# Starting the first expert of a mixture-of-experts layer on half of its tokens, with its first weight split beforehand

**Trace summary.** How to read it: one execution, slowest core, us unless ns; L and a number is a source line. 1 busy time by engine, 2 the same in 40 slices (tenths; PEclk the granted TensorE clock), 3 DMA queues, 4 the chain that set the end, 5 groups by cost and what they waited for, 6 DMA issues and landing times. The chain is left out here.

```text
span 2686.0 us, 41531 instructions
## 1 busy us (share of the span) xinstructions
PE 2300.6 (86%) x14220; PEld 1662.8 (62%) x14220; DVE 1591.0 (59%) x2975; ACT 1081.7 (40%) x2624; POOL 1370.3 (51%) x1506
## 2 busy tenths in 40 slices
PE   6826999999985999999979998599989354899996
PEld 5713666666662555555635554499976354799996
DVE  7797999999984111111111106566668685577786
ACT  5134555555541010110100001455549454676773
POOL 1066777777713767677556665011110761465654
PEclk9997999999997999999989998799999556899998
DMA  3046888888845666666569994100003442333310
GB/s 123 3 142 228 311 306 311 299 314 305 288 142 190 213 200 218 197 201 216 154 213 302 302 296 124 48 0 0 0 0 99 127 148 57 82 91 78 76 50 3
DMA packets 231438, 433.49 MB, mean 161 GB/s; under 512 B 39427, under 2 KB 190421, under 8 KB 226023
## 3 DMA queue, kind: packets, MB, share of 16 engines
q1 hardware_dynamic: 168856, 231.09, 26.6%
q0 software_dynamic: 55408, 135.05, 17.0%
q10 hardware_dynamic: 7008, 65.21, 6.3%
HBM read 329.94 MB, written 108.14 MB: 163 GB/s over the span
## 5 line engine op out<-in xcount | busy, mean ns | idle before, releaser
L861 POOL DMA_INDIRECT e_row_ring<-table,row_source x620 | 594.0, 958 | 266.4 <-issue 226.9
L1416 POOL DMA_INDIRECT e_row_ring<-table,row_source x360 | 345.1, 959 | 229.1 <-issue 188.0
L965 PE MATMUL ps<-e_counts,x 128*128 128x512 f16 (+1 forms) x1372 | 398.5, 372 | 12.4 <-DMA e_counts<-counts 11.8
L1538 PE MATMUL ps<-e_counts,x 128*128 128x512 f16 (+1 forms) x1568 | 390.8, 374 | 19.5 <-DMA e_counts<-counts 17.6
L805 ACT CAST e_staging<-ps 128x392 f16<-128x392 f32 x640 | 307.8, 487 | 245.2 <-PE ps L956 223.1
L899 DVE TENSOR_TENSOR e_hot_hi<-digits,ps 128x1568 f16<-128x1568 f16 x160 | 284.6, 1779 | 0.0
L956 PEld LDWEIGHTS ps<-e_hot_hi,e_hot_lo 128*128 128x128 f16 x1280 | 178.3, 145 | 138.1 <-ACT e_staging L805 25.8
L965 PE MATMUL ps<-e_counts,agg 128*128 128x512 f16 x980 | 235.6, 382 | 14.8 <-DMA e_counts<-counts 14.8
L1538 PEld LDWEIGHTS ps<-e_counts,x 128*128 128x128 f16 x1568 | 152.9, 98 | 135.2 <-DMA e_counts<-counts 18.0
L956 PE MATMUL ps<-e_hot_hi,e_hot_lo 128*128 128x196 f16 x1280 | 217.4, 256 | 21.2 <-DVE e_hot_hi L899 15.2
L896 DVE TENSOR_TENSOR e_hot_lo<-digits,ps 128x1024 f16<-128x1024 f16 x160 | 194.6, 1216 | 49.7 <-PE ps L956 48.4
(11 more groups left out here) (434 smaller groups left out, 5079.3 us busy)
## 6 DMA issues: line engine op xcount, KB each, us to landing
e_counts<-counts SPq DMA_DIRECT2D x161, 896.0 KB
counts<-e_staging ACTq DMA_DIRECT2D x40, 1568.0 KB
exp_w<-in_ffn_w SPq DMA_DIRECT2D x16, 1024.0 KB
e_row_ring<-table,row_source POOLq DMA_INDIRECT x980
table<-x SPq DMA_DIRECT2D x98, 128.0 KB, 2.0
e_counts<-counts SPq DMA_DIRECT2D x14, 672.0 KB
heads_table<-proj_out SPq DMA_DIRECT2D x49, 130.0 KB, 2.9
x<-in_x SPq DMA_DIRECT2D x1, 6144.0 KB
```

The costliest lines, as they stand in the source:

```text
L861: nc.gpsimd.indirect_dma_start(out=row_ring[:, x % (row_groups * G), :], out_offset=None, in_=table[:, :], in_offset=bass.IndirectOffsetOn ...
L965: mm = nc.tensor.matmul(block_ps(b, k), own[:, h, half_of(k, half)], ring[:, n % S, 0:tiles_of(b), h % L, :], start=(h == 0 and half == 0) ...
L1416: nc.gpsimd.indirect_dma_start(out=row_ring[:, x % (row_groups * G), :], out_offset=None, in_=table[:, :], in_offset=bass.IndirectOffsetOn ...
L1538: mm = nc.tensor.matmul(block_ps(b, k), m.h[:, h, half_of(k, half)], ring[:, n % S, 0:tiles_of(b), h % L, :], start=(h == 0 and half == 0) ...
```

**Timings so far.**

| what | value |
| --- | --- |
| time, median of 3 runs | 2683.53 us (2682.87 to 2687.97) |
| the profiled execution | 2687.69 us, its span 2686.0 us |
| PE busy over the span | 2300.6 us (86%) |
| DVE / ACT / POOL busy over the span | 1591.0 / 1081.7 / 1370.3 us |
| granted PE clock, mean over the span | 0.932 of full |
| first gather of the expert stage begins | 2275.04 us |
| first `up` matmul | 2294.50 us |
| PE busy from 2280 to 2300 us, granted clock | 10.32 of 20 us, 0.53 |
| PE busy from 2300 to 2320 us, granted clock | 20.00 of 20 us, 1.00 |
| PE busy from 2400 to 2686 us, granted clock | 262.83 of 286 us, 0.97 |

**Computes.**

```python
C = max(1, math.ceil(CAPACITY_FACTOR * T / E))          # 977
logits = x @ gate_w + gate_b
probs = jax.nn.softmax(logits, axis=-1)
idx = jnp.argmax(probs, axis=-1)
...
buf = jnp.zeros((E, C, D), dtype=h.dtype).at[idx, pos_safe].set(x, mode='drop')
hmid = jax.nn.relu(jnp.einsum('ecd,edf->ecf', buf, w1) + b1[:, None, :])
ybuf = jnp.einsum('ecf,efd->ecd', hmid, w2) + b2[:, None, :]
...
y_tok = ybuf[idx, pos_g] * (prb * kept)[:, None]
y = jnp.nan_to_num(y_tok.reshape(B, L, D), nan=0.0, posinf=10000.0, neginf=-10000.0)
x = x + y
```

**Change tried.** For the first expert alone, four tiles are normalized, turned and split before its products begin. The other four are turned by TensorE between the first four `up` products; their normalization on ScalarE is placed behind the relu and the rounding of hidden blocks 0 to 3, and their rounding and splitting one block later. The normalization of the second expert's tiles moves into blocks 4 to 7, two per block. The first weight is rounded and split ahead of the tiles. TensorE waits for four split tiles before the first half, and for eight before the second.

```diff
             def expert(e, p, first=False, last=False):          # TensorE
-                pe.wait_ge(cols_split, (e + 1) * TE)
                 for h in range(2):
+                    pe.wait_ge(cols_split, T if first and not h else (e + 1) * TE)
                     for f in range(F):
                         up(e, p, h, f, first)
                         if f >= LAG:
                             down(e, h, f - LAG, first)
+                        if first and not h and f < T:
+                            turn(0, T + f)
                         if h and not last:
                             turn(e + 1, f)
...
-            for i in range(TE):
+            for i in range(T):
                 turn(0, i, first=True)
             expert(0, 0, first=True)
@@ ScalarE
                         if h == 0 and f == 0 and not first:
                             round_w2(e)
-                        if h == 0 and not last:
-                            norm_rows(e + 1, f)
+                        if first and not h and f < T:
+                            norm_rows(0, T + f)
+                        if first and not h and 1 <= f <= T:
+                            round_cols(0, 0, T + f - 1)
+                        if h == 0 and not last and (not first or f >= T):
+                            for i in (f,) if not first else (2 * (f - T), 2 * (f - T) + 1):
+                                norm_rows(e + 1, i)
...
-            for i in range(TE):
+            round_w1(0, first=True)
+            for i in range(T):
                 norm_rows(0, i)
                 if i:
                     round_cols(0, 0, i - 1)
-            round_cols(0, 0, TE - 1)
-            round_w1(0, first=True)
+            round_cols(0, 0, T - 1)
             round_w2(0, first=True)
@@ VectorE
                         if h == 0 and f == 0 and not first:
                             split_w2(e)
+                        if first and not h and 1 <= f <= T:
+                            split_cols(0, 0, T + f - 1)
...
-            for i in range(TE):
+            split_w1(0)
+            for i in range(T):
                 split_cols(0, 0, i)
-            split_w1(0)
             split_w2(0)
```

**After the run.** About level: a run takes 0.27% more time than it did.

The changed kernel took 2692.01 us (median of 12 runs, 2685.07 to 2697.80) against 2685.23 us for the kernel before on the same chips (12 runs, 2681.43 to 2688.42). The ratio is 1.0027 with a 95% interval of 1.0017 to 1.0037: it is slower by 7 us, between 5 and 10. The profiled execution took 2690.90 us and its span is 2689.2 us.

A forecast was written before the change was run, and what follows sets the result against it. TensorE was taken to bound the expert stage from the first product on. Terms: -8.3 us for the start, +13.4 for longer rounds, +1 to 1.8 for the clock, so 6 to 7 slower: 2689.5 us, range 2683.5 to 2693.0.

The forecast's parts named there:

- The cause and the direction: First four blocks: turn 4 + f waits for ScalarE behind product f's relu and rounding; 6 to 7 us slower, chance of over 0.2% 0.58.
- The length of a round: First four blocks: matmul to relu, normalization, semaphore and transposes take 5.25 us at the lower clock; four rounds 21.0 against 7.58.
- the 3.75 us that it had given for the full clock: Strongest opposite case: clock rises during first product and holds, rounds take 3.75 us, time 2682.7 us, about as before.
- The start: Ahead of the first product: no wait for tiles 4 to 7 and first weight; starts near 2286.2, 8.3 us earlier.
- The clock behind the rounds: After the four rounds: the slow start of matmuls, 0.43 instead of 0.23 us apart, falls there, costing 1 to 1.8 us.
- No slack later: After the rounds: nothing later has slack on TensorE to take the lost time back.
- The first weight ahead: Ahead of the first tile: rounding the first weight, 2 us, hides in ScalarE's 11.80 us of idle time.

**Why the prediction was right, and where it was not.**

The forecast was 2689.5 us, slower by 6 to 7 us; the kernel measured 2692.01 us against 2685.23, slower by 7 us (5 to 10). The forecast started from 2683.53 us for the kernel before, so 1.7 of the 2.5 us between 2689.5 and 2692.01 lie in that level. Times with a plus are counted from the first gather of the expert stage, and the first half of the expert ends at its first bias add. The main cause of the slowdown is a round trip between two engines in the first four hidden blocks. TensorE turns one more tile behind each product, that turn waits for ScalarE's normalization of the tile, and ScalarE reaches the normalization only behind the relu and rounding of the product just made. TensorE stood still for 1.93 us ahead of each of the four turns, and the four blocks took 17.77 us instead of 7.58. The lower granted clock that came with the waits is the smaller part: of the 11.77 us added between the first product and the end of the first half, 2.89 went away when the waits were filled with matmuls, and 8.96 when the normalization alone was moved. In that kernel, with the normalization ahead of ScalarE's wait for the product, no turn waited for it, the four blocks took 10.31 us, and the kernel ran at 0.9981 of before (0.9968 to 0.9993) instead of 1.0027.

- **The cause and the direction.** The forecast named this chain from the order of the instructions, and the trace shows each of its links.
- **The length of a round: mis-sized.** The forecast put it at 5.25 us at the lower clock, four times, 21.0 us. Measured were 5.20, 5.03, 3.77 and 3.77 us, 17.77 in all. The first two are as forecast, and the last two are the 3.75 us that it had given for the full clock. The term that was off is how long the clock stays low: it rose near the end of the second round, although TensorE had been busy for 6.37 of the 10.23 us of the first two. With only the order of the tiles changed, and the first weight split behind them as before, the four rounds have the same instructions and the same waits of 1.93 us; there a traced execution kept the lower clock almost to the end of the fourth round and took 20.57 us. The Trainium skill (TensorE: Matmul & The Clock Gate, Part 1: The HAM clock gate) says that the throttled state is the default, that activity releases it, and that the point at which this happens varies from run to run. The two traces agree in that the rise came some 9 us behind the first product in one and some 19 us in the other, but they are of two kernels, so that it varies between runs of one kernel is not shown here.
- **The start: mis-sized.** The forecast had the first product 8.3 us earlier, counting on the old pace of the tiles. Measured from the first gather it came 6.25 us earlier (+13.21 against +19.46). The step missed that the load of the second expert's first weight, 1 MB, waits only for the split of the first expert's, and so was issued at +2.82 instead of +20.48, among the gathers. With that load held back until four tiles were split, the tiles came at the old pace again and the first product at +11.43, 8.03 us earlier than before, close to the 8.3 of the forecast. Read against the start of the span, this miss can't be seen: 2285.57 us was measured and 2286.2 forecast, as the stage happened to begin 2.68 us earlier in that execution. The Trainium skill (Trainium Kernel Development and Optimization, Key Constraints) says that transfers issued from the queues of SyncE, ScalarE and GpSimd run on the same 16 DMA engines and interleave; the third and the fourth tile, normalized 3.0 and 1.9 us later than before, agree.
- **The clock behind the rounds: the size right by luck.** Forecast was 1 to 1.8 us, for a clock that stays low through the rounds and has its slow start behind them; the rest of the half took 18.65 us against 17.07, 1.58 more, at a mean clock of 0.91. But the clock had been at full in the last two rounds, and fell once more behind them. Where it did stay low through the rounds, in the execution of 20.57 us, the rest took 17.14 us, so there the term was nothing. With TensorE's waits filled by matmuls that nobody reads, the rest took 17.15 us at 1.00. By these two traces the slower clock, in the rounds and behind them, is worth 2.87 us in all (the half ended at +46.76 instead of +49.63).
- **No slack later: right.** From the end of the first half to the end of the span it is 366.85 us before and 367.21 after.
- **The first weight ahead.** The forecast took it as hidden in ScalarE's idle time, and it is, but it gained nothing. Alone in the kernel before, the ratio was 1.0000 (0.9987 to 1.0013), with the first product at +19.62 against +19.46: the load that it releases early takes back what it saves.

That the total came out so near is in part luck. The two mis-sized terms nearly cancel: 2.05 us less gained at the start, 3.2 us less lost in the rounds. By the traces the half ends 5.52 us later, where the forecast's sum says 6 to 7, and 7 us were timed. The interval of the timing (5 to 10) holds both, and what else may lie between them is open.

**What to carry to other kernels.**

When work of one engine is slotted between the products of another, follow a whole round through both instruction streams: an operation that needs nothing of a product still waits for it if it stands behind the operation that does. Put such an operation ahead of the wait; here that one move turned 7 us lost into 5 us gained (by the traces, 5.52 lost into 3.01 gained). And when a step is done earlier, look for what its semaphore releases: here a prefetch of 1 MB that had come behind a stretch of small gathers delayed them once it started among them.

**What the runs showed that was not expected.**

- **The clock rose while TensorE stood still.** In the changed kernel it went from the lower level to full in the middle of TensorE's wait for the second of its late turns. The windows of that wait (us, busy us of PE, PEld, DVE, ACT and POOL, granted clock, DMA share, GB/s):

```profile
2293.68:2294.20 0.52, 0.00 (x0) 0.00 (x0) 0.00 (x0) 0.49 (x1) 0.48 (x2) 0.50 1.12 376
2294.60:2295.00 0.40, 0.00 (x0) 0.00 (x0) 0.00 (x0) 0.40 (x2) 0.40 (x1) 1.00 1.09 356
```

- **The clock fell while TensorE was busy.** In the changed kernel it was at full in the last two rounds, and fell when the gaps had ended:

```profile
2304.35 0.39 PE L1894 MATMUL ps<-exp_cols_lo,exp_w_hi 128*128 128x512 f32 x1
2304.58 0.58 PE L1894 MATMUL ps<-exp_cols_hi,exp_w_hi 128*128 128x512 f32 x1
2304.96 0.42 PE L1894 MATMUL ps<-exp_w_hi,exp_hid_lo 128*128 128x256 f32 x1
...
2307.53 0.63 PE L1894 MATMUL ps<-exp_cols_hi,exp_w_lo 128*128 128x512 f32 x1
2307.95 0.43 PE L1894 MATMUL ps<-exp_cols_lo,exp_w_hi 128*128 128x512 f32 x1
2308.23 0.39 PE L1894 MATMUL ps<-exp_cols_hi,exp_w_hi 128*128 128x512 f32 x1
```

  The same matmul of 512 columns takes 0.39 us, then 0.63 (at 2307.53), and 0.39 again from 2308.23. TensorE had no gap from 2303.14 on; what it did before that was 10.04 us of work in 17.77. So work without a gap ran at the lower clock behind gaps that had themselves passed at full. The fall was there again with the load of the next weight held back (18.68 us for the rest of the half) and not with the gaps filled (17.15). It was not there either in the execution that kept the lower clock through the same gaps (17.14), so the gaps alone don't settle it; what does is open.
- **A load of 1 MB delayed gathers of 128 KB by 2 to 3 us.** The third tile was normalized at +10.16 to +10.59 in the four kernels with the early load, and at +7.16 to +7.46 in the three where the load came behind the tiles: before, with the load held back, and with the first weight split behind the four tiles.
